# Products inside the 32-token blocks in 32x32 array tiles, from a head-major decay buffer, in nine turns

## The edit

The decay buffer is laid out head-major, (tile, head, token), from cumulated decays that are stored head-major too, for which TensorE makes them by head and turns them back. The placement transfers and the zeroed buffers go. The product inside a block is now a matmul of 32 rows, 32 columns and 32 moving columns, one for each block, head pair and member of the pair, each row group writing a bank of its own. It is issued in the turn of its group, and the finish of a group moves one turn ahead: turns -1 to 7. The low half of the output weights moves from VectorE to GpSimd, the norm weight from the output weights to the hidden values, and D * x to ScalarE. The banks, the order within a turn, and the order of the output projection at the end change with it.

```diff
-        cB = [spread_c[:, g].rearrange("p (t h) -> p t h", h=QTR) for g in range(2)]
+        cB = [spread_c[:, g].rearrange("p (x h t) -> p x h t", x=TT, h=QTR) for g in range(2)]
...
-        placed_m = [v.rearrange("p (x t h) -> p x t h", x=2, h=QH) for v in units]
...
-        eb = [decays[:, b] for b in range(2)]
+        eb = [decays[:, 0], decays[:, 1], units[1][:, 0:TT * QH * BL]]
+        heads_c = units[0][0:HEADS, KD * NBCD:KD * NBCD + L]
...
-        TURN = range(-1, NX + 1)
+        TURN = range(-1, NX)
...
-                sp.dma_start(cums[g].rearrange("t p h -> p t h"), c32[:, g]).then_inc(cs_w[g], 16)
+                h = slice(g * QTR, (g + 1) * QTR)
+                sp.dma_start(cums[:, :, h, :].rearrange("t j h s -> h (t j) s"),
+                             heads_c[h].rearrange("h (x s) -> h x s", s=BL)).then_inc(cs_w[g], 16)
 
             def cums_in(g):
                 sp.wait_ge(cs_w[g], 16)
                 for j in range(NB):
                     r = slice(j * BL, (j + 1) * BL)
-                    src = cums[g:g + 1, :, r, :].rearrange("g t s h -> g t (s h)").to_broadcast([BL, TT, BL * QTR])
+                    src = cums[:, j:j + 1, g * QTR:(g + 1) * QTR, :].rearrange("t j h s -> j t (h s)").to_broadcast(
+                        [BL, TT, BL * QTR])
...
-                for u in (2 * n, 2 * n + 1) if 0 <= n < NX else ():
-                    if u < 3:
-                        sp.wait_ge(s_zero, u + 2)
-                    sp.wait_ge(prd, u + 1)
-                    if u >= 3:
-                        sp.wait_ge(ind, u - 2)
-                    v = eb[n % 2].rearrange("p (y x n) -> p y x n", y=2, x=2)[:, u % 2]
-                    for j in range(NB):
-                        r = slice(j * BL, (j + 1) * BL)
-                        sp.dma_start(placed_m[u % 3][r, :, r].rearrange("p x t h -> p x (t h)"), v[r]
-                                     ).then_inc(placed[u % 3], 16)
...
-            def cleared(g):
-                pool.wait_ge(win_low[g], 1)
-                nc.gpsimd.memset(units[g], 0.0).then_inc(s_zero, 1)
-
-            cleared(0)
             nc.gpsimd.memset(worka[:, 0:1536], 0.0).then_inc(s_zero, 1)
-            pool.wait_ge(dar, 1)
-            cleared(1)
...
-                    eb[c % 2].rearrange("p (x t h) -> p x t h", x=TT, h=QH),
-                    cB[(c // 2) % 2].rearrange("p (x t) h -> p x t h", x=TT)[:, :, :, h],
-                    c32[:, c // 2, :, h].unsqueeze(2).to_broadcast([P, TT, BL, QH]), ALU.subtract).then_inc(subd, 1)
+                    eb[c % 3].rearrange("p (x h t) -> p x h t", x=TT, h=QH), cB[(c // 2) % 2][:, :, h],
+                    c32[:, c // 2, :, h].unsqueeze(3).to_broadcast([P, TT, QH, BL]), ALU.subtract).then_inc(subd, 1)
+
+            def low_of_wout(k):
+                pool.wait_ge(wout_high, k + 1)
+                nc.gpsimd.tensor_tensor(wout_l[:, k, :], wst[:, k % 2], wout_h[:, k, :],
+                                        ALU.subtract).then_inc(wout_low, 1)
...
+            def hidden_out(z):
+                act.wait_ge(yd, z + 1)
+                nc.scalar.activation(hth[:, z, :], hg[z % 2], ACT.Identity, scale=nw[:, z:z + 1]).then_inc(hid, 1)
+
+            def squared(z):
+                act.wait_ge(sqa, z + 1)
+                nc.scalar.activation(sqb, hg[z % 2], ACT.Square).then_inc(sqd, 1)
...
+                    nc.scalar.activation(hg[n % 2], xall[n % 3], ACT.Identity, scale=dcol[:, n:n + 1]).then_inc(skd, 1)
+                    act.wait_ge(ld_wout[n % 2], 16 * (n // 2 + 1))
+                    nc.scalar.activation(wout_h[:, n, :], wst[:, n % 2], ACT.Copy).then_inc(wout_high, 1)
...
-                    v = eb[n % 2][:, half * 512:(half + 1) * 512].rearrange("p (x h) -> p x h", h=QH)
+                    v = eb[n % 3][:, half * 512:(half + 1) * 512].rearrange("p (x h t) -> p x h t", x=2, h=QH)
                     nc.vector.tensor_tensor(
-                        v, v, gm32[:, 2 * half:2 * half + 2].rearrange("p x t -> p (x t)").unsqueeze(2
-                                                                      ).to_broadcast([P, 2 * BL, QH]),
+                        v, v, gm32[:, 2 * half:2 * half + 2].unsqueeze(2).to_broadcast([P, 2, QH, BL]),
                         ALU.mult).then_inc(prd, 1)
...
+            def hidden_low(z):
+                dve.wait_ge(hid, z + 1)
+                nc.vector.scalar_tensor_tensor(out=htl[:, z, :], in0=hg[z % 2], scalar=nw[:, z:z + 1],
+                                               in1=hth[:, z, :], op0=ALU.mult, op1=ALU.subtract).then_inc(lod, 1)
...
-                if 0 <= i < NX:
-                    dve.wait_ge(lnd, i + 1)
-                    dve.wait_ge(etd[i % 3], 16 * (i // 3 + 1))
-                    nc.vector.tensor_tensor(et[:, i % 3, E64:], et[:, i % 3, E64:], ps[:, 3, :], ALU.mult).then_inc(wd, 1)
+                if y >= 1:
+                    hidden_low(y - 1)
                 if y >= 0:
+                    dve.wait_ge(ind, y + 1)
+                    dve.wait_ge(etd[y % 3], 16 * (y // 3 + 1))
+                    nc.vector.tensor_tensor(e[:, E64:].rearrange("p (b n) -> p b n", b=2),
+                                            e[:, E64:].rearrange("p (b n) -> p b n", b=2),
+                                            ps[:, U64_BANK:U32_BANK + 1, 0:UW], ALU.mult).then_inc(wd, 1)
                     dve.wait_ge(fsd, y + 1)
-                    spread_u = own.mark(nc.vector.tensor_tensor(e[:, 0:E64], e[:, 0:E64], ps[:, 6, tail], ALU.mult))
-                    dve.wait_ge(ind, 2 * y + 2)
-                    if y >= 2:
-                        dve.wait_ge(sqd, y - 1)
-                    nc.vector.scalar_tensor_tensor(out=h, in0=xall[y % 3], scalar=dcol[:, y:y + 1], in1=ps[:, 7, :],
-                                                   op0=ALU.mult, op1=ALU.add).then_inc(yrd, 1)
-                if i == 0:
-                    win_split(3)
+                    spread_u = own.mark(nc.vector.tensor_tensor(e[:, 0:E64], e[:, 0:E64], ps[:, FS_BANK, 0:TAIL], ALU.mult))
+                    dve.wait_ge(skd, y + 1)
+                    nc.vector.tensor_tensor(by_tile(h), by_tile(h),
+                                            ps[:, IN0:IN0 + NB, TAIL:].rearrange("p j (x t) -> p x j t", x=TT),
+                                            ALU.add).then_inc(yrd, 1)
                 if n == 0:
                     mix_masks()
-                if 0 <= n < NX:
+                    state(n, 0)
+                if n < NX:
+                    mask(n)
+                if 0 < n < NX:
                     state(n, 0)
                 if 2 <= c < NX:
                     conv(c + 2)
-                if n == 0:
-                    mask(n)
                 if i == 0:
                     win_split(4)
+                if n < NX:
+                    state(n, 1)
                 if y >= 0:
                     own.wait(spread_u)
                     dve.wait_ge(yrd, y + 1)
@@ -1019,25 +1032,18 @@
                     odd = h.rearrange("p (x u t) -> p x u t", u=2, t=BL)[:, :, 1, :]
                     added_o = own.mark(nc.vector.tensor_tensor(
                         odd, odd, e[:, E32:].rearrange("p (x t) -> p x t", t=BL), ALU.add))
+                if n < NX:
+                    state(n, 2)
+                if y >= 0:
                     own.wait(added_o)
                     dve.wait_ge(gsd, y + 1)
                     nc.vector.tensor_tensor(h, h, gs[:, y % 3], ALU.mult).then_inc(yd, 1)
-                if 0 <= n < NX:
-                    state(n, 1)
-                    if n:
-                        mask(n)
-                    state(n, 2)
-                if y >= 0:
-                    dve.wait_ge(hid, y + 1)
-                    nc.vector.tensor_tensor(htl[:, y, :], h, hth[:, y, :], ALU.subtract).then_inc(lod, 1)
-                if 0 <= n < NX:
-                    dve.wait_ge(wout_high, n + 1)
-                    nc.vector.scalar_tensor_tensor(out=wout_l[:, n, :], in0=wst[:, n % 2], scalar=nw[:, n:n + 1],
-                                                   in1=wout_h[:, n, :], op0=ALU.mult,
-                                                   op1=ALU.subtract).then_inc(wout_low, 1)
-                if i == 7:
-                    first_low(0)
-                    first_low(1)
+                if i == -1:
+                    win_split(3)
+
+            hidden_low(NX - 1)
+            first_low(0)
+            first_low(1)
...
-            by_quarter = da[:].rearrange("p t (g n) -> p g t n", n=QTR)
             by_block = da[:].rearrange("p t (q h) -> p q t h", h=QH)
-            nc.tensor.matmul(ps[:, 2, 0:TT * HEADS], incl[BL][:], by_quarter, start=True, stop=True).then_inc(cum, 1)
+            for tt in range(TT):
+                ins = nc.tensor.matmul(ps[0:HEADS, 2, tt * P:(tt + 1) * P], da[:, tt], incl[BL][:], start=True, stop=True)
+            ins.then_inc(cum, 1)
             proj(1)
+            pe.wait_ge(hcd, 1)
+            for tt in range(TT):
```

(194 more changed lines are left out.)

19 lines of the change are left out of this document (6 added, 13 removed).

## What the kernel has to compute

```
proj = hidden_states @ in_proj_w.T            # gate, xBC, dt
xBC = silu(causal conv of 4 taps);  x, Bm, Cm = split(xBC)
dt = softplus(dt + dt_bias);  A = -exp(A_log) # 64 heads of 16, state 128
y[t] = sum over s <= t of (C[t] . B[s]) * exp(cum[t] - cum[s]) * dt[s] * x[s]   # per head
y = (y + D * x) * silu(gate)
y = y * rsqrt(mean(y * y) + eps) * norm_w;  x = x + y @ out_proj_w.T
```

## Baseline

| | |
|---|---|
| time, median of 3 | 486.6 us (486.57 to 487.37) |
| span of the profiled execution | 485.8 us (cores 480.4 to 485.8) |
| mean granted TensorE clock of its core | 0.954 |
| busy: TensorE, VectorE, ScalarE, GpSimd | 90%, 69%, 50%, 19% |
| instructions of TensorE (matmul records) | 3320 |
| placement transfers (room<-decays) | 64, of 64 KB, 2.5 us to landing |

### Its profile

The page is one execution under the profiler, slowest core; times in us unless marked ns, Lnnn a source line. Parts: engine busy times, 40 slices in busy tenths (PEclk is TensorE's granted clock), DMA queues, the critical chain, the costliest instruction groups (busy, mean ns, idle before and its releaser), DMA issues.

```text
span 485.8 us, 9509 instructions; the slowest of 8 cores (480.4 to 485.8 us)
## 1 busy us (share of the span) xinstructions
PE 436.9 (90%) x3320; PEld 304.6 (63%) x3320; DVE 337.5 (69%) x512; ACT 242.2 (50%) x325; POOL 90.6 (19%) x100
## 2 busy tenths in 40 slices
PE   0798799999999937757999999999999999999997
PEld 0556666666665525333985885867858678587683
DVE  2678958888888888886486685683875748748131
ACT  1579636655552533752465663563553636636020
POOL 5355634554531003012600000000000000000000
PEclk9899699999999967958999999999999999999999
DMA  5977577353466942010687478475594774843001
GB/s 129 279 211 162 112 164 161 97 180 96 97 144 197 304 160 86 3 44 1 210 268 240 151 228 263 154 230 169 160 291 124 247 221 134 279 130 110 2 1 43
DMA packets 59775, 76.23 MB, mean 157 GB/s; under 512 B 6544, under 2 KB 43920, under 8 KB 59344
## 3 DMA queue, kind: packets, MB, share of 16 engines
q1 hardware_dynamic: 58576, 75.51, 53.6%
q10 hardware_dynamic: 1152, 0.12, 0.2%
HBM read 70.50 MB, written 0.92 MB: 147 GB/s over the span
## 4 chain that ended last, share of the span: by engine, by line
PE 66%; DVE 12%; issue 8%; ACT 6%; POOL 2%; DMA 2%; SPq 1%; DVEq 1%; POOLq 0%; ACTq 0%
PE ps L1310 19%; PE ps L1311 19%; PE ps L1312 19%; PE ps L1466 3%; DMA spread_c<-in_upT 2%; PE ps L1450 1%; PE ps L1453 1%; SPq L484 1%; POOL xs L562 1%; DVE win L944 1%; PE ps L1557 1%; DVE wsc L1140 1%; ACT decays L727 1%; DVE cacc L890 1%; PE ps L1438 1%
## 5 line engine op out<-in xcount | busy, mean ns | idle before, releaser
L1310 PE MATMUL ps<-bT,win 128*128 128x256 bf16 x256 | 69.8, 273 | 1.0 <-DVE cT L1238 1.0
L1311 PE MATMUL ps<-cT,win 128*128 128x256 bf16 x256 | 69.8, 273 | 0.0
L1312 PE MATMUL ps<-bT,workb 128*128 128x256 bf16 x256 | 69.8, 273 | 0.0
L1312 PE MATMUL ps<-bT,win 128*128 128x256 bf16 x256 | 69.8, 273 | 0.0
L1310 PE MATMUL ps<-bT,worka 128*128 128x256 bf16 x256 | 69.8, 273 | 0.0
L1311 PE MATMUL ps<-cT,worka 128*128 128x256 bf16 x256 | 69.8, 273 | 0.0
L1290 DVE TENSOR_TENSOR gs<-cacc,ps 128x512 f32<-128x512 f32 x32 | 21.9, 683 | 55.4 <-ACT cacc L825 55.2
L825 ACT ACTIVATE cacc<-ps 128x512 f32<-128x512 f32 x32 | 18.8, 588 | 62.6 <-PE ps L1312 62.6
L817 ACT ACTIVATE xn<-gs 128x512 bf16<-128x512 f32 x32 | 20.1, 629 | 59.8 <-DVE gs L1290 57.5
L1293 DVE TENSOR_TENSOR spread_c<-gs,xn 128x512 bf16<-128x512 f32 x32 | 23.3, 728 | 27.0 <-ACT xn L817 27.0
L1273 DVE TENSOR_TENSOR workb<-room,worka 128x1024 bf16<-128x1024 f32 x32 | 37.4, 1221 | 2.8 <-ACT worka L647 2.8
(11 more groups left out here) (274 smaller groups left out, 979.1 us busy)
## 6 DMA issues: line engine op xcount, KB each, us to landing
room<-in_downT SPq DMA_DIRECT2D x32, 512.0 KB, 5.3
room<-in_gateT SPq DMA_DIRECT2D x30, 512.0 KB, 5.2
room<-in_upT SPq DMA_DIRECT2D x30, 512.0 KB, 5.4
room<-in_winT SPq DMA_DIRECT2D x4, 1024.0 KB, 14.3
spread_c<-cums SPq DMA_DIRECT2D x16, 256.0 KB, 5.3
room<-decays SPq DMA_DIRECT2D x64, 64.0 KB, 2.5
et<-spread SPq DMA_DIRECT2D x8, 448.0 KB
wst<-in_woutT SPq DMA_DIRECT2D x8, 256.0 KB, 6.9
```

Source lines behind the costliest of these rows:

```text
L1310: nc.tensor.matmul(dst, wh, mh, start=first, stop=False)
L1311: nc.tensor.matmul(dst, wh, ml, start=False, stop=False)
L1312: return nc.tensor.matmul(dst, wl, mh, start=False, stop=last)
```

## Timing with the edit

Run time went up by 12.0%.

| | before | after |
|---|---|---|
| time, median | 486.99 us (486.57 lowest) | 545.01 us (541.93 to 548.85) |
| ratio after / before, 95% interval | | 1.120 (1.113 to 1.127) |
| span of the profiled execution | 485.8 us | 541.9 us (cores 524.9 to 541.9) |
| mean granted TensorE clock of its core | 0.954 | 0.887 |
| busy TensorE | 436.9 us, 90% | 442.5 us, 82% |

The kernel is 58 us slower. TensorE's busy time hardly grew. What grew is time in which it does nothing. These are the longest waits of TensorE between 50 and 215 us of the changed kernel: in all, times, longest.

A forecast was written before the change was run, and what follows sets the result against it. The prediction took TensorE to set the pace of the turns. From 486.6 us it added 11.6 us for the products inside the blocks and took off 3 us of small gains: 495 us, between 477 and 520.

The forecast's parts named there:

- the term that gave it: Products inside the blocks: TensorE work rises by 1.45 us a turn, 11.6 us in eight turns.
- TensorE sets the pace of the turns before: Turns from 86.10 to 113.05 us: TensorE busy 13.20 to 13.25 of 13.45 to 13.50 us, VectorE 11.6 to 11.8.
- Taking the placement transfers away frees nothing in the turns: In the turns, placement transfers run beside TensorE's work, so removing them frees nothing there by itself.
- The products cost 5.3 us a turn instead of 3.84: Products inside the blocks: 256 records at 36 ns a pair give 4.6 us; with an addition for starts, 5.3 us.
- Small gains of 3 us: Output-weight split off VectorE, first product not awaiting transfers, shorter last turn: 3 us, partly eaten by extra transposes before the loop.
- The other side: In the turns, sixteen tiles run at once, products take about 2 us, VectorE's 12.3 us chain bounds: 475 us; faster 0.33.
- The far case: Products inside the blocks stay at 60 ns a record, 15.4 us a turn, near 575 us; held unlikely.

## Looking back

### Why the prediction was wrong

I predicted 495 us (477 to 520); it came to 545.01 us, beyond the far end of the range, in the direction forecast. The direction was right by luck: the term that gave it had the wrong sign, and the two causes of the loss had no term at all.

**Main cause.** The 128 small products of a turn are 512 TensorE instructions, which execute at about 5.4 ns each (256 records in 2.7 to 2.8 us, each with its weight load). TensorE's instructions come in blocks of 16 KB, 256 of them, by DMA, and at that pace the second block that a burst asks for is not there. TensorE stood still for 51 us in nine gaps on the slowest core, 2.4 us when nothing else moved, 8.8 to 13.7 us when the block came behind data transfers; TensorE went on 1.35 to 1.6 us after a block had landed. After a gap the clock was at its lower level (0.887 in the mean against 0.954), and TensorE's busy time grew by 5.6 us although the products themselves fell from 31.3 to 22.6 us. Reading the products' operands as bf16, which halves their instructions and their work with all 128 in place, gave back 36 of the 58 us (508.91 us); leaving the products out gave back 42 us (503.31 us), and adding only such a burst to the kernel before cost 53 us (540.13 us), 25 us of it work and the rest gaps.

The Trainium skill (page "Runtime: NRT & Kernel Launch", section "Instruction fetch mechanics") says that the instruction memory is a FIFO refilled in 16 KiB blocks of 256 instructions by the sequencer's own DMA queue. The trace agrees: 39 packets of 16 KB, and gaps one to three times 256 instructions apart. The same section says that the fetch is hidden because instructions are dispatched more slowly than they arrive; here the measurement differs, with 256 instructions worked off in 1.3 to 1.4 us and 2.4 us of idle time behind them with empty DMA queues.

**Second cause.** The new DRAM layout of the cumulated decays, for which the sum had no term. Its broadcasts took 10.2 us instead of 5.3, the transfers beside them 11.5 instead of 6.9, and the instruction blocks came later as well. Putting that layout back alone gave 525.43 us, 20 us less. With it and the halved records together the kernel took 486.51 us, the time of before within 0.3%; as the halved records are also 12 us less work, a small third cost may hide in that. Whether the wider steps of the reads or the way of writing makes the layout slow was not separated; the edit changes both.

**Step by step.**
- *TensorE sets the pace of the turns before.* Right: 13.2 of 13.45 us busy, and with nothing but a burst added, 25 us of work and 33 us of gaps, the time grew by 53 us.
- *Taking the placement transfers away frees nothing in the turns.* No run contradicts it: with the products left out a later turn was only 0.35 us shorter. The step left out that TensorE's instructions come through the DMA queues too, and that the slower broadcasts would fill these.
- *The products cost 5.3 us a turn instead of 3.84, from 28 + 8 ns for a pair of records.* This is the step that failed. They took 2.8 us of work, 11 ns a record: the term had the wrong sign. It took the cost of a record from products with 128 rows and 128 moving columns, at 60 ns, and it did not carry over to 32 rows and 32 columns. The number of tiles is not the reason: the burst added to the kernel before used four column tiles, as the old products do, and ran at 12 ns a record. And the sum had no term for bringing the instructions, so that a gain of 1 us a turn stood against gaps of 2.2 to 13.7 us.
- *Small gains of 3 us, from VectorE and a shorter last turn.* Not seen in the time. With half the instructions and fast transfers the later turns took 13.1 us, 0.35 us less than before, and the time was the same.
- *The other side: TensorE's turn falls under VectorE's chain, 475 us.* The products did shrink, to 2.8 us where the step had about 2, and something other than TensorE's work then sets the turn, but at another size: with the products left out the later turns are bound by a ring over the engines (projection, ScalarE, convolution on VectorE, SiLU with its table load, transposes) of 13.1 us, not 12.3, a figure that came from no row. What these turns gained is 0.35 us each.
- *The far case, near 575 us at 60 ns a record.* The time went a good part of the way there, for another reason; the records took 11 ns.

### What to carry to other kernels

Cutting matmuls into small ones makes a stretch of TensorE instructions that is short in time and long in bytes. Count its instructions, and the time they execute in: at 256 in about 1.35 us this trace starved in bursts of 512. At the same pace a burst of 256 instructions nearly did not, once the broadcasts were fast. Look for "issue" gaps at steps of 256 instructions, and for what else is in the DMA queues then. And ask of each intermediate buffer in DRAM which addresses one transfer reads, not only how many bytes.

### What the runs showed of the hardware

- A block of 256 instructions arrived with 2.2 to 2.4 us of idle time behind 1.3 us of work in turns with little other DMA traffic, and with 8.8 to 13.7 us in the first turns, among broadcasts; three later gaps took 3.3 to 4.6 us. The packet itself moved in 0.9 to 1.4 us, once in 3.2 us, and TensorE went on 1.35 to 1.6 us after it had landed.
- From the second turn on a burst of 512 instructions ran over one block boundary without a stop and stood still at the second, after 188 records (376 instructions) or after 253 (506).
- Sixteen 32x32 tiles with 32 moving fp32 columns ran at 11 ns a record, weight load included, and four column tiles of 32 rows with 32 columns at 12 ns; four column tiles of 128 rows with 128 columns at 60 ns.
- A broadcast of 256 KB out of four 2 KB blocks in DRAM took 10.2 us with the blocks 32 KB apart and 5.5 us with them 8 KB apart, on eight cores at once. The small pieces in which the buffer is written moved apart with them.
- After each of the nine gaps the granted clock was at its lower level, 1.2 GHz, for some us: a large matmul took 0.43 us, then 0.22 us.
